# The second copy of the keys' high part: a DMA inside SBUF in place of a VectorE copy

**Trace summary.** How to read it: one execution, slowest core, us unless ns; L and a number is a source line. 1 busy time by engine, 2 the same in 40 slices (tenths; PEclk the granted TensorE clock), 3 DMA queues, 4 the chain that set the end, 5 groups by cost and what they waited for, 6 DMA issues and landing times.

```text
span 556.1 us, 9700 instructions
## 1 busy us (share of the span) xinstructions
PE 533.2 (96%) x2933; PEld 463.9 (83%) x2933; DVE 432.3 (78%) x633; ACT 372.2 (67%) x668; POOL 303.1 (55%) x288
## 2 busy tenths in 40 slices
PE   7898999999999999999999999999999999899996
PEld 6878787887889888898888988889788998787886
DVE  5947687688787887878877888778887786989973
ACT  5655567567784667657777486765867647778773
POOL 1565257684276742865448752578516681274442
PEclk9999999999999999999999999999999999999999
DMA  3010000001000010001000010000100000000011
GB/s 115 1 38 2 0 1 0 2 2 58 0 21 0 18 38 0 19 0 57 0 0 19 0 57 0 0 19 0 57 0 0 19 1 19 1 2 18 3 39 38
DMA packets 4630, 9.21 MB, mean 17 GB/s; under 512 B 896, under 2 KB 1408, under 8 KB 4608
## 3 DMA queue, kind: packets, MB, share of 16 engines
q1 hardware_dynamic: 4464, 8.80, 4.7%
q10 hardware_dynamic: 144, 0.13, 0.1%
HBM read 4.74 MB, written 4.19 MB: 16 GB/s over the span
## 4 chain that ended last, share of the span: by engine, by line
PE 80%; DVE 7%; ACT 6%; issue 5%; POOL 1%; DMA 1%; ACTq 0%; DVEq 0%
PE trans L485 17%; PE accum L509 9%; PE accum L511 9%; PE accum L510 9%; PE scores L450 5%; PE scores L475 5%; PE scores L451 4%; PE scores L452 4%; PE misc L450 3%; PE misc L452 3%; PE misc L451 3%; PE misc L536 3%; ACT probs L621 2%; DVE pt_lo L753 2%; ACT pt_hi L630 2%
## 5 line engine op out<-in xcount | busy, mean ns | idle before, releaser
L753 DVE TENSOR_TENSOR pt_lo<-trans,pt_hi 128x512 fp32r<-128x512 f32 x256 | 164.6, 685 | 56.4 <-ACT pt_hi L630 54.9
L630 ACT ACTIVATE pt_hi<-trans 128x512 fp32r<-128x512 f32 x256 | 139.7, 597 | 79.2 <-PE trans L485 77.9
L743 DVE TENSOR_REDUCE neg_max<-scores 128x1 f32<-128x1024 f32 x128 | 155.7, 1216 | 2.2 <-PE scores L452 1.3
L621 ACT ACTIVATE probs<-scores,neg_max 128x1024 f32<-128x1024 f32 x128 | 143.8, 1124 | 4.2 <-DVE neg_max L743 3.8
L485 PE MATMUL trans<-ident,probs 128*128 128x128 f32 x1024 | 135.5, 275 | 10.9 <-DVE pt_lo L753 7.2
L485 PEld LDWEIGHTS trans<-ident,probs 128*128 128x128 f32 x1024 | 115.0, 141 | 26.1 <-DVE pt_lo L753 8.4
L450 PE MATMUL scores<-phi_hi,theta_hi 128*128 128x512 f32 x112 | 57.0, 509 | 0.1
L509 PE MATMUL accum<-pt_hi,g_hi 128*128 128x512 f32 x136 | 54.4, 400 | 0.0
L510 PE MATMUL accum<-pt_lo,g_hi 128*128 128x512 f32 x136 | 53.5, 394 | 0.0
L511 PE MATMUL accum<-pt_hi,g_lo 128*128 128x512 f32 x136 | 53.4, 393 | 0.0
L858 POOL TENSOR_TENSOR theta_hi<-proj_full,zero 128x512 fp32r<-128x512 f32 x14 | 14.5, 1038 | 60.2 <-ACT proj_full L649 60.2
(11 more groups left out here) (161 smaller groups left out, 1067.6 us busy)
## 6 DMA issues: line engine op xcount, KB each, us to landing
out_dram<-o_sb SPq DMA_DIRECT2D x15, 256.0 KB, 2.0
x_raw<-x_dram SPq DMA_DIRECT2D x7, 512.0 KB, 3.6
x_raw<-x_dram SPq DMA_DIRECT2D x2, 256.0 KB, 3.7
w_all<-weights_t_dram SPq DMA_DIRECT2D x1, 336.0 KB, 3.8
out_dram<-o_sb SPq DMA_DIRECT2D x2, 128.0 KB, 1.9
w_all<-weights_t_dram ACTq DMA_DIRECT2D x1, 128.0 KB, 3.8
g_bias_rows<-g_bias_dram SPq DMA_DIRECT2D x1, 64.0 KB, 3.4
col<-columns_dram SPq DMA_DIRECT2D x1, 2.5 KB, 3.1
```

Of the source, the lines that this page charges most:

```text
L621: nc.scalar.activation(probs[:, k % 2, :], scores[:, k % 2, :], ACT.Exp, bias=neg_max[:, k % 4:k % 4 + 1], accum_out=row_sum[:, slot(gb), ...
L630: nc.scalar.activation(pt_hi[:, gb % 2, 4 * bank:4 * bank + 4, t * P:(t + 1) * P], trans[:, cols(bank)].rearrange("p (n q) -> p n q", n=4) ...
L743: nc.vector.tensor_reduce(neg_max[:, k % 4:k % 4 + 1], scores[:, k % 2, :], AX.X, ALU.max, negate=True).then_inc(max_ready, 1)
L753: nc.vector.tensor_tensor(pt_lo[at], trans[:, cols(bank)].rearrange("p (n q) -> p n q", n=4), f(pt_hi[at]), ALU.subtract).then_inc(pt_lo_r ...
```

**Timings so far.**

| what | us |
|---|---|
| time, median of 3 runs (lowest, highest) | 558.24 (557.75, 558.55) |
| span of the profiled execution | 556.1 |
| PE busy | 533.2 (96%) |
| DVE busy | 432.3 (78%) |
| ACT busy | 372.2 (67%) |
| POOL busy | 303.1 (55%) |

**Computes.**

```python
# first layer
theta, phi, g = conv(x, theta_w, theta_b), conv(x, phi_w, phi_b), conv(x, g_w, g_b)   # (8, 128, 1024)
attn = softmax(einsum('bcn,bcm->bnm', theta, phi))
y = einsum('bnm,bcm->bnc', attn, g).reshape(B, 128, 32, 32)
x = (1 - w) * x + w * conv(y, wz_w, wz_b)
# second layer, CK = 16
q, k, v = Wq @ x + bq, Wk @ x + bk, Wv @ x + bv       # 16, 16 and 128 rows
att = softmax(einsum('bdi,bdj->bij', q, k) / sqrt(16))
out = gamma * einsum('bcj,bij->bci', v, att)
fused = Wf @ concat([out, x]) + bf
```

**Modification.** DVE no longer copies the high part of the keys into rows 32 to 63. SP issues a DMA from SBUF to SBUF in its place, of 32 partitions with 512 float32 each (64 KB), as soon as ACT has written the high part in rows 0 to 31. The semaphore `k_copied` becomes two, one for each half, and PE waits for both before the first scores of the second layer of an image.

```diff
-        k_copied = sem("k_copied")
+        k_copied = [sem("k_copied_0"), sem("k_copied_1")]
...
+                for kind, b, h in SCHEDULE[k][0] + SCHEDULE[k][1]:
+                    if kind == "qk":
+                        keys = k_of(b)
+                        sp.wait_ge(qk_hi_ready, halves(b, h, it, 2))
+                        sp.dma_start(f(keys[ROW:2 * ROW, cols(h)]), f(keys[0:ROW, cols(h)])).then_inc(k_copied[h], 16)
                 gb = drained_block(k)
...
-                    pe.wait_ge(k_copied, halves(b, 1, it))
+                    for half in range(2):
+                        pe.wait_ge(k_copied[half], 16 * (b + 1) + 16 * it)
...
-
-                    nc.vector.tensor_copy(k[two, cols(h)], f(k[0:ROW, cols(h)])).then_inc(k_copied, 1)
                     return
```

**Effect.** New time over old: 0.9853, so faster.

| | median us | span of the profiled execution |
|---|---|---|
| before | 558.15 (557.75 to 558.55) | 556.1 |
| changed | 549.7 (549.43 to 551.45) | 547.7 |

The changed kernel takes 0.9853 of the time of before, with a 95% interval of 0.9832 to 0.9873. That is 8.45 us by the medians and 8.4 us by the spans. A second series gave 549.84 beside 557.92 for before, 8.1 us less.

What follows compares the result with a forecast made beforehand. PE held 80% of the chain, so DVE edits pay only where PE waits for DVE, mainly behind copies held by POOL. 7.1 + 0.8 + 0.2 - 0 = 8.1 us off 558.2 gives 550.1 us, range 549.0 to 553.5.

Steps and rivals of the forecast that it cites:

- The held copies: First qk group of the five loop passes: copies held until POOL finishes x_lo delay pt_lo and PE; 7.1 us won.
- Nothing given back: Loop passes: ACT, idle 1.97 us ahead of the second qk group, follows the earlier PE; the whole win stays.
- Step 108: PE waits 1.51 us for pt_lo behind two image 6 copies; removing them wins 0.8 us, low bound 0.45.
- Step 11: DVE's 0.42 us copy precedes work PE waits 0.30 us for; 0.2 us won, between 0 and 0.3.
- The other copies, nothing: Second groups of passes, step 14, images 7 and 0: PE has no wait the copy causes; 0 us.
- The DMA, nothing: Landing in 2.0 us like a store, inside margins of 3.25 us (image 7) and 3.76 (image 0); price 0.
- The partial win: ACT or DVE takes over PE's stalls, so only the marked waits, 5.33 us, come back: 552.9 us; chance 0.19.
- The held `pt_lo`: In the passes pt_lo is held by POOL in the copy's place; 1.4 us gained, 556.8 us; chance 0.05.
- PE's order takes the win back: The win is hidden anyway, since the chain has 80% PE: 558.2 us; chance 0.05.
- The late landing: DMA lands past the margins at images 7 and 0, PE stalls; slower, from 558.4 us on; chance 0.05.

Runs made afterwards that it cites:

- The eleven together: Kernel before with the DMA for every copy except those of the first qk group of each loop pass; 556.64 us, ratio 0.9972.
- Three trips: Changed kernel with each DMA made three times in a row, each waiting for the one before, PE for the last; 557.57 us, ratio 0.9985.
- copy from PSUM: Kernel before with DVE computing the second high part from PSUM (misc plus bias) instead of copying it from SBUF; 553.85 us, ratio 0.9918.
- the copy one step later: Kernel before with the DVE copy kept but put one step later, behind the next pt_lo; 551.37 us, ratio 0.9879.
- two trips: Changed kernel with each DMA made twice in a row, the second waiting for the first, PE for the second; 552.17 us, ratio 0.9885.

**Why the prediction was right, point by point.**

The forecast was 550.1 us and the result 549.7; the span fell by 8.4 us where the sum had 8.1.

**The held copies, 7.1 us.** 7.2 by the length of the passes, 7.4 by the kernel that changes these five alone. The mechanism was as stated: the copy ends 0.28 us behind POOL's instruction, moves when that instruction is cut in two, and costs nothing once `pt_lo` stands ahead of it. The step that carried it was to measure the stall between two matmuls (2.24 against 0.87) and not by the marked wait of 1.01. The difference is the second half of the transposes, which waited as well.

**Nothing given back.** Right. ACT's idle time ahead of the second group is 1.93 us, nearly unchanged.

**Step 108, 0.8 us.** 0.9 by the length of the tail, and the exponential became the wait's cause, 0.68 us for some 0.7.

**Step 11, 0.2 us.** From the first matmul to the first image load it is 120.9 us before and 120.7 after, and PE's wait of 0.30 us for `y_lo` is gone. Among executions without the slow start this stretch differs by 0.1 us between kernels that copy by the same means here, so the size is near what can be read.

**The other copies, nothing.** Right by the traces, though not tried apart. With DMAs in place of the second groups' copies alone a pass is 0.05 us shorter (267.01 for 267.21 over four), and from behind step 108 to the end, with image 7, it is 77.7 us for 77.8. The eleven together gave 1.35 us for the 1.0 of steps 108 and 11, and 0.35 us is within that run's interval of about 0.6 us to either side.

**The DMA, nothing.** Right: 1.9 to 2.0 us to landing, and no wait. The row of the stores was the right one to take, though 64 KB landed no sooner than 256 KB do.

**The rivals.** The partial win is excluded by 7.4 us for the five. The held `pt_lo` is excluded by its 1.29 us beside `x_lo`. That PE's order takes the win back fails with the 8.4 us themselves. The late landing was the right mechanism at the right place, but mis-sized: I wrote that it eats the win only from a landing of 7.6 us on. Three trips land near 5.9 us, and little of the win was left (0.35 us by the medians, 0.5 by the spans), since I had priced PE's wait alone and not the clock behind it.

**What to carry to other kernels.**

Look at the spread of one line's durations: when the same shape takes 0.42 us in one place and 2.2 in another, look for what another engine runs just then, and whether the queue behind it is on the path. Before work goes to another engine or to a DMA, ask whether it could stand one place later in its own queue; here that alone was worth 6.5 of the 8.1 us that the DMA brought in the same series. Here a DMA in the place of a copy was free because its 2 us landed ahead of the reader, so write that margin down for each reader, the first and the last above all.

**What the runs showed of the hardware.**

- The DVE copy from SBUF to SBUF waited for the end of the POOL instruction that was running (`x_lo`, which reads and writes SBUF), and ended 0.28 us behind it, whether that took 2.40 or 1.29 us. It went ahead of POOL's next one, which became 0.18 us longer. DVE instructions with an input in PSUM (0.75 and 1.29 us) ran beside POOL at their usual length.
- A DMA of 64 KB from 32 partitions of SBUF to 32 others landed in 1.9 to 2.0 us, like a store of 256 KB.
- PE waited 2.02 and 2.51 us in the kernel with three trips, and its clock was granted at 0.50 behind both. Waits of 1.51 us (kernel before) and 2.00 us (copy from PSUM, profiled run) left it at 1.00; four other executions of the latter kernel list 0.996 or 0.997. The two falls cost 2.9 us, beside 5.0 us of delay by the waits themselves.
- The slow start: in three traced executions of twelve (one each of the changed kernel, the copy one step later, and two trips) the first matmuls of the first layer, from 6.12 to 6.24 us on, took 0.63 us each where they take 0.40 in the others, as long as at the granted clock of 0.50 in the kernel with three trips. The profile lists the clock as 1.00 all the while. For the changed kernel the span was 549.7 with it and 547.7 without. Why, the runs don't settle.
